# Audio tower on one core: weight means spread over the last loop turn, fold steps apart, fillers in the setup, another order of the value products

## What was changed

- `ones` is filled first and has a semaphore of its own. TensorE starts with six fp32 products of `ones` before it waits for the first weights, and has one more product, whole or half as wide, in each of seven places of the setup.
- The second six-fold `keep_clock` of the setup becomes four-fold, the 18-fold one behind the last projection 15-fold.
- The centering of the ten late weight blocks leaves its place behind the first turn and is done two blocks at a time behind slots 2 to 6 of the last turn; the wait of TensorE for it stays ahead of the tail.
- The two TensorE products of the fold move from group 81 to group 84, VectorE's reading of them from group 83 to 86; VectorE's two instructions that they need stay at group 80.
- The twelve value products of an attention step go round the four column groups of the output, where before three in a row wrote to the same one.

```diff
-CONSTS = 5
+CONSTS = 4
+MEANS_AT, MEANS = 2, 2
...
+            def start_clock(n, width=P):
+                for _ in range(n):
+                    nc.tensor.matmul(ps[:, 0, 0:width], ones[:, :], ones[:, 0:width], start=True, stop=True)
...
+            pe.wait_ge(ones_made, 1)
+            start_clock(6)
             pe.wait_ge(w0_in, 2 * 16)
             pe.wait_ge(w0_step, 3)
             nc.tensor.transpose(setup_ps[:, 0:GROW], w0[0:GROW, :], id_f[0:GROW, 0:GROW]).then_inc(w0_turned, 1)
+            start_clock(1, P // 2)
             pe.wait_ge(gram_made, 1)
             nc.tensor.matmul(setup_ps[0:GROW, 64:64 + GROW], w0T[:, :], w0T[:, :], start=True, stop=True).then_inc(w0_turned, 1)
+            start_clock(1)
             pe.wait_ge(gram_made, 2)
...
             last.then_inc(gband_made, 1)
+            start_clock(1, P // 2)
             pe.wait_ge(gband_ready, 1)
             chunk_turn(0, 0)
+            start_clock(1)
             chunk_gram(0)
+            start_clock(1)
             chunk_turn(1, 1)
+            start_clock(1)
             chunk_gram(1)
             keep_clock(6, 0)
             pe.wait_ge(w0_step, W0_SPLIT)
             batch_turn(0, 0, 1, 2, first=True)
             batch_multiply(0)
-            keep_clock(6, 0)
+            keep_clock(4, 0)
...
-            pe.wait_ge(cw_ready, 2)
+            pe.wait_ge(cw2_ready, BLOCKS - EARLY_BLOCKS)
...
-                if g.n == FOLD_AT + 1:
+                if g.n == FOLD_AT + 4:
                     pe.wait_ge(fold_scaled, 2)
                     nc.tensor.matmul(ps[:, 7, 0:E], ones[:, :], proj_g[:, :], start=True, stop=True)
...
             project(2)
             turn_tokens1(1)
-            keep_clock(18, 7)
+            keep_clock(15, 7)
             turn_tokens1(2)
...
-                    for h in range(HEADS):
-                        r, c = h // 3, h % 3
-                        last = nc.tensor.matmul(ps[32 * r:32 * r + 32, 7, TT * c:TT * c + TT], vext[:, a, 4 * c + r, :],
-                                                attT[a % 2][:, h, :], start=True, stop=True)
+                    for c in range(3):
+                        for r in range(4):
+                            last = nc.tensor.matmul(ps[32 * r:32 * r + 32, 7, TT * c:TT * c + TT], vext[:, a, 4 * c + r, :],
+                                                    attT[a % 2][:, 3 * r + c, :], start=True, stop=True)
...
+            pool.memset(ones[:, :], 1.0).then_inc(ones_made, 1)
             pool.memset(neg_half[:, :], -0.5).then_inc(consts, 1)
             pool.memset(eps[:, :], EPS).then_inc(consts, 1)
-            pool.memset(ones[:, :], 1.0).then_inc(consts, 1)
...
-            dve.wait_ge(cw2_in, 16)
-            weight_means(EARLY_BLOCKS, BLOCKS, 2)
-            dve.wait_ge(cmean_step, 4)
-            for k in range(EARLY_BLOCKS, BLOCKS):
-                last = nc.vector.tensor_scalar(cw[:, k, :], cw[:, k, :], cmean[:, k:k + 1], None, ALU.add)
-            last.then_inc(cw_ready, 1)
+            def center_weights(j):
+                if j == 0:
+                    dve.wait_ge(cw2_in, 16)
+                first = EARLY_BLOCKS + MEANS * j
+                weight_means(first, first + MEANS, 2 + 2 * j)
+                dve.wait_ge(cmean_step, 4 + 2 * j)
+                for k in range(first, first + MEANS):
+                    nc.vector.tensor_scalar(cw[:, k, :], cw[:, k, :], cmean[:, k:k + 1], None, ALU.add).then_inc(cw2_ready, 1)
...
             for s in range(NS):
                 step(ITERS - 1, s, True)
+                if 0 <= s - MEANS_AT < (BLOCKS - EARLY_BLOCKS) // MEANS:
+                    center_weights(s - MEANS_AT)
...
-                if g.n == FOLD_AT + 3:
+                if g.n == FOLD_AT + 6:
                     dve.wait_ge(fold_summed, 1)
```

More of the change, by code:

```diff
@@ L428, in audio_tower @@
         x_in, x_rest_in, w0_in, tables_in, cw_in, cw2_in, col_in = (sem(n) for n in ("x_in", "x_rest_in", "w0_in", "tables_in", "cw_in", "cw2_in", "col_in"))
-        consts = sem("consts")
+        consts, ones_made = sem("consts"), sem("ones_made")
         w0_step = sem("w0_step")
@@ L432, in audio_tower @@
             sem(n) for n in ("w0_turned", "gram_made", "gband_made", "gband_ready"))
-        cmean_step, cw_ready = sem("cmean_step"), sem("cw_ready")
+        cmean_step, cw_ready, cw2_ready = sem("cmean_step"), sem("cw_ready"), sem("cw2_ready")
         pair_high, pair_low = sem("pair_high"), sem("pair_low")
```

## What the kernel has to compute

```python
def reference(x, ...):                       # x: (64 clips, 4000 samples) fp32
    h = x[:, None, :]
    for w, g, b, s in zip(conv_ws, ln_gs, ln_bs, strides):   # 7 layers, 128 channels
        h = conv1d(h, w, s)                  # taps 10,3,3,3,3,2,2; strides 5,2,2,2,2,2,2
        h = gelu(layernorm_over_channels(h) * g + b)
    h = layernorm(h) * fln_g + fln_b         # 12 frames a clip, 128 channels
    h = h @ proj_w + proj_b                  # 192 wide
    h = h + attention(layernorm(h))          # 12 heads of 16, within each clip
    n = layernorm(h)                         # 768 tokens
    routed = top2_of_8_experts(n)            # silu(n @ gate) * (n @ up) @ down
    shared = (silu(n @ ws_gate) * (n @ ws_up)) @ ws_down
    a = sigmoid(n @ sg_w + sg_b)
    return h + a * shared + (1 - a) * routed
```

## Where the time went without the edit

| | |
|---|---|
| median of 3 runs | 551.38 us (549.63 to 551.57) |
| profiled execution, its own time | 551.6 us |
| its span | 549.8 us |
| TensorE matmul busy | 523.4 us, 95% |
| VectorE busy | 317.9 us, 58% |
| ScalarE busy | 279.3 us, 51% |
| GpSimd busy | 282.7 us, 51% |
| share of TensorE in the chain that ended last | 80% |

### Profiler output for the unedited kernel

How to read it: one execution, slowest core, us unless ns; L and a number is a source line. 1 busy time by engine, 2 the same in 40 slices (tenths; PEclk the granted TensorE clock), 3 DMA queues, 4 the chain that set the end, 5 groups by cost and what they waited for, 6 DMA issues and landing times.

```text
span 549.8 us, 11508 instructions
## 1 busy us (share of the span) xinstructions
PE 523.4 (95%) x4055; PEld 494.0 (90%) x4055; DVE 317.9 (58%) x703; ACT 279.3 (51%) x424; POOL 282.7 (51%) x348
## 2 busy tenths in 40 slices
PE   4888999999999999999999999989999989999997
PEld 3778999999999999999998998978588889999997
DVE  3558766666767666767653556665399656221212
ACT  1456666666767676767653467533255544111111
POOL 2474757484848484848333498545034400134444
PEclk9999999999999999999999999999999999999999
DMA  6300000000000000000007000003300030500001
GB/s 164 98 2 1 2 1 0 0 0 0 0 0 0 0 0 0 0 0 0 1 17 328 1 2 1 2 5 91 123 2 1 1 87 2 232 0 1 0 1 43
DMA packets 7926, 16.62 MB, mean 30 GB/s; under 512 B 1424, under 2 KB 6607, under 8 KB 7128
## 3 DMA queue, kind: packets, MB, share of 16 engines
q1 hardware_dynamic: 7896, 16.21, 8.8%
HBM read 14.41 MB, written 1.79 MB: 29 GB/s over the span
## 4 chain that ended last, share of the span: by engine, by line
PE 80%; DVE 6%; ACT 5%; issue 5%; POOL 1%; SPq 1%; DMA 0%; POOLq 0%; DVEq 0%; ACTq 0%
PE ps L653 30%; PE ps L948 6%; PE ps L698 6%; PE ps L635 4%; PE ps L661 3%; PE ps L663 3%; PE ps L662 3%; PE ps L602 3%; ACT early L1009 2%; PE ps L927 2%; PE ps L931 2%; PE ps L928 2%; PE ps L929 2%; PE ps L930 2%; PE ps L627 2%
## 5 line engine op out<-in xcount | busy, mean ns | idle before, releaser
L653 PE MATMUL ps<-shared,x 128*128 128x128 f32 (+1 forms) x792 | 125.3, 307 | 0.5 <-ACT x L1000 0.5
L993 ACT ACTIVATE sq<-ps 128x512 f32<-128x512 f32 (+3 forms) x107 | 60.1, 562 | 120.9 <-PE ps L663 71.4
L653 PEld LDWEIGHTS ps<-shared,x 128*128 128x128 f32 x792 | 110.5, 191 | 6.0 <-ACT x L1000 0.7
L1162 POOL TENSOR_TENSOR rstd<-vare,neg_half 128x4 f32<-128x4 f32 (+3 forms) x107 | 102.7, 960 | 9.7 <-POOL vare L1159 2.6
L1159 POOL TENSOR_TENSOR vare<-var,eps 128x4 f32<-128x4 f32 (+3 forms) x107 | 28.1, 262 | 125.1 <-DVE var L1303 124.9
L653 PE MATMUL ps<-shared,early 128*128 128x128 f32 x672 | 89.7, 276 | 0.9 <-ACT early L1000 0.7
L1303 DVE TENSOR_REDUCE var<-sq 128x4 f32<-128x512 f32 (+3 forms) x107 | 67.9, 634 | 38.9 <-ACT sq L993 38.7
L653 PEld LDWEIGHTS ps<-shared,early 128*128 128x128 f32 x672 | 83.4, 192 | 1.5 <-ACT early L1000 0.9
L1154 POOL TENSOR_TENSOR rstd<-vare,neg_half 128x10 f32<-128x10 f32 x40 | 78.6, 1968 | 7.6 <-DVE vare L1276 6.3
L1310 DVE TENSOR_TENSOR yn<-ps,rstd 128x512 f32<-128x512 f32 (+3 forms) x107 | 68.2, 637 | 10.6 <-POOL rstd L1162 10.3
L1000 ACT ACTIVATE x<-ps,col 128x512 f32<-128x512 f32 (+3 forms) x96 | 71.4, 744 | 3.9 <-PE ps L698 3.9
(11 more groups left out here) (196 smaller groups left out, 908.5 us busy)
## 6 DMA issues: line engine op xcount, KB each, us to landing
x<-gate_table SPq DMA_DIRECT2D x1, 3072.0 KB, 9.1
shared<-in_down SPq DMA_DIRECT2D x1, 1728.0 KB, 8.4
wg_a<-in_gate SPq DMA_DIRECT2D x1, 1152.0 KB, 5.1
wg_b<-in_gate SPq DMA_DIRECT2D x1, 1152.0 KB, 8.8
wu_a<-in_up SPq DMA_DIRECT2D x1, 1152.0 KB, 11.2
wu_b<-in_up SPq DMA_DIRECT2D x1, 1152.0 KB, 13.4
shared<-in_x SPq DMA_DIRECT2D x2, 450.0 KB, 7.0
shared<-in_conv_w SPq DMA_DIRECT2D x1, 640.0 KB, 8.6
```

What stands on the lines that cost most here:

```text
L653: return nc.tensor.matmul(prod[g.bank][:, P * t:P * (t + wide)], src[:, P * frame:P * frame + P], cw[:, base + block:base + block + wide, ...
L993: nc.scalar.activation(sq[:, g.par, 0:g.tiles * P], prod[g.bank][:, 0:g.tiles * P], ACT.Square, scale=P ** -0.5).then_inc(sq_done, 1)
L1162: pool.tensor_tensor(rstd[:, g.par, 0:t], vare[:, g.par, 0:t], neg_half[:, 0:t], ALU.pow).then_inc(rstd_done, 1)
```

## A guess before measuring

The prediction took TensorE, 95% busy, to bound the kernel. Its terms, -1.4 + 0.2 - 1.3 - 2.2 - 0.3 - 0.1, summed to -5.1 us, so 546.3 us, range 544.2 to 548.8.

## Timing with the edit

New time over old: 0.990, so faster.

| | before | changed |
|---|---|---|
| median | 551.48 us (4 runs, 549.63 to 551.79) | 545.59 us (4 runs, 544.40 to 546.69) |
| ratio, 95% interval | | 0.990 (0.9865 to 0.9934) |
| profiled execution, its own time | 551.6 us | 546.69 us |
| its span | 549.8 us | 544.9 us |
| TensorE matmul busy | 523.4 us, 95% | 523.8 us, 96% |

The changed kernel is about 1% faster. Its executions lie near 546.6 and near 544.5 us, those of the kernel before near 551.5 and near 549.7, and the two traces compared here are of the longer kind on both sides, so they have to explain 4.9 us.

What follows compares the result with a forecast made beforehand.

Steps and rivals of the forecast that it cites:

- Means: Behind the first turn, TensorE's 1.40 us idle wait for VectorE, held up by the ten blocks, is gained whole: minus 1.4 us.
- 0.2 for the last turn: In the last turn VectorE, without chunk work, can take two blocks a slot; 0.2 us allowed as a cost.
- Fold: TensorE's 1.33 us wait for VectorE's two instructions of the same moment vanishes three groups later: minus 1.3 us.
- this meeting: Fold meets the rounding of feed-forward weights; one of three parts of the opposite case, together about 551.5 us.
- Setup: Up to the first Gelu, early work lifts TensorE's clock before 6 us and four fast fillers free it: 2.2 us counted of 2.9.
- Value products: In the attention steps, they lie mostly under VectorE and GpSimd work: 0.1 us gained.
- Fillers behind the last projection: The 18 fillers take 4.18 us; three fewer give at most 0.7 us, counted as 0.3.

## Looking back

### Why the prediction was right in its sum, and where its steps were not

The forecast was 546.3 us, 5.1 less; the medians differ by 5.9 us (551.48 to 545.59, ratio 0.990, interval 0.9865 to 0.9934), the two profiled executions by 4.9. **The main cause of the gain are two waits of TensorE that are gone: with the means moved and the fold's steps set apart and nothing else, the kernel took 547.75 us (ratio 0.9926, 0.9907 to 0.9946) and its span was 2.9 us shorter.** The order of the value products gave 1.1 to 1.2 us of span, the setup 0.4, the shorter filler run behind the last projection 0.4. Two of the forecast's five terms, the setup and the value products, were wrong by 1.8 and 1.0 us in opposite directions. That the sum came out so close is in part luck.

- **Means, forecast 1.4 less 0.2 for the last turn: measured 1.65, and with means and fold alone 1.65 too, less 0.12 lost ahead of it in the setup.** TensorE's wait of 1.40 us for VectorE behind the first turn is gone, and what follows is work of TensorE without gaps, so it came through whole; the 0.25 us beyond it are not assigned. The last turn charges nothing. VectorE spends 0.41 + 0.17 + 2 x 0.28 = 1.1 us on each pair of blocks there, but has no samples to prepare any more, and TensorE shows no wait over 0.2 us in it.
- **Fold, forecast 1.3: measured 1.31, as a gain of 2.26 and a return of 0.95.** At the old place the wait of 1.33 us and the 0.66 us of the two products both went, and 0.27 us more that are not assigned. The products came back three groups later with the same 0.66. Another 0.29 came back two groups behind: VectorE's reading of the fold (0.35 + 0.35 us) and a rounding of feed-forward weights (0.74) now stood in one slot. The forecast had named this meeting among the ways to lose, and it did cost that, but the total is as forecast. With means and fold alone the fold gave 1.4.
- **Setup, forecast 2.2: measured 0.42. This is the step that failed.** It said that early products lift TensorE to its higher level before 6 us. In the profiled executions they did not: the band product took 1.77 us (1.78 before), the layer-0 product at 16.4 us 1.22 us (1.22 before), and the level rose at about 20 us in both. The run of four fillers in place of six let the first convolution start at 19.09 instead of 19.88 us, but it still began at the lower level, and 0.42 us was left at the next Gelu of layer 0. Even that hung on when the level rose: without any early products the filler run was as short and the convolution started at 19.16 us, but the level rose at about 21.4 us instead of 20.3, and this Gelu started 0.11 us later than in the kernel before. A longer gapless run at the start did lift the level: with thirty early products it rose at 5.7 us, with twelve at 4.4, with a band product of 1.05 us and a span of 542.9 us against 544.8 beside it. With twelve the Gelu started 2.25 us earlier than in the kernel before, so the price of 2.2 us was about right and its condition failed. Six end at 3.9 us, and behind them the work has gaps again. All this is read from one profiled execution of each kernel, two of the changed one; over the timed executions twelve early products took 545.12 us and six 545.65, no difference. The Trainium skill, page "TensorE: Matmul & The Clock Gate", section "What's actually happening", puts it as "the default state is throttled, and activity releases the throttle". The trace with thirty agrees: 0.21 us from record to record at the start, 0.11 once the gapless products had gone on up to 5.7 us.
- **Value products, forecast 0.1: measured 1.1, and 1.2 with their order alone. This term was mis-sized.** It took the blocks for hidden under VectorE and GpSimd, and for six of eight that is so: from the first to the last of GpSimd's eight multiplications it is 30.72 us in the kernel before and 30.64 in the changed one. But the last two blocks stand behind GpSimd's last multiplication, on a chain of TensorE, ScalarE and VectorE in which nothing hides them, and each lost 0.57 us (1.27 to 0.70). Nor had the forecast said that the order alone would nearly halve a block. Products that go round the four column groups overlap more than three in a row to the same one: in the new order four records start within 0.02 us, in the old one the closest four within 0.08. The Trainium skill, page "TensorEngine Tiling (Array Packing)", section "Key Properties", says: "Tiles operate independently". This case's traces agree, with 24 records in 0.70 us for 1.27.
- **Fillers behind the last projection, forecast 0.3: measured 0.36.** Three fewer take 0.67 us off, then the turn behind them waits 0.26 us for VectorE instead: the filler run had been the later of the two by 0.4.

Between the 4.9 us of the profiled pair and the 5.9 of the medians lies how many executions happened to be of the kind that is about 2 us shorter: two of four of the changed kernel, one of four of the kernel before. Longer against longer the gain is 5.0 us, shorter against shorter 5.1, and a second measurement beside the kernel before gave 5.0 (550.66 to 545.65). What makes an execution a shorter one stays open; the kernel before has both kinds too, without early products. Open, too, is whether the early products caused the earlier rise that their kernel shows (20.3 against 21.4 us), which is worth the 0.4 us of span by which the kernel without them is longer.

### What to carry to other kernels

Look for places where the engine that sets the end waits for an instruction issued in the same slot, and give the two a few slots' distance: both such waits here came back whole, but the moved work keeps its own cost and may meet another at its new place. Ask of every block that runs under other engines whether its last instances do too, since the end of a loop is where a hidden block comes into the open. Where fillers are to lift TensorE's clock, read from the products' own durations whether they did: six here bought no faster product ahead of 20 us, twelve did in the profiled execution. And taking fillers out ahead of real work gained little here where that work still ran at the lower level.

### What the runs showed of the hardware that was not expected

- TensorE was busy for 18.2 of the first 20 us of the changed kernel by its records, beginning at 1 us, and for 12.4 of them in the kernel before, and stayed at its lower level until about 20 us in both; with twelve early products, 4.5 us without a gap, it rose at 4.4 us. Once up it can fall again under work with small gaps: with twelve early products the level was high from about 4.4, low from 11.2 to 14.6 us, and high again.
- The rise is not at the same time in kernels that had done the same work until then, 5.7 us with thirty early products and 4.4 with twelve, nor in two executions of the changed kernel, 20.3 and 20.0 us. The Trainium skill, page "TensorE: Matmul & The Clock Gate", section "What's actually happening", says that it varies between runs of one kernel, since what watches the activity does not start anew with the kernel; 20.3 against 20.0 agrees.
- The row of the granted clock reads 1.00 at the very start of a trace even where every product takes twice its later time (0 to 4 us with twelve early products, records 0.21 us apart against 0.11 later). At the start of a kernel the level is read from the durations.
- Twelve small products of 96 rows by 32 columns take 1.27 us when three in a row write to one column group, and 0.70 us when neighbours write to different ones.
